# Laying the decay maxima of pairs 2 to 4 along a partition in a fused mLSTM cross-attention and mixture-of-experts kernel

## The chip, the cores and the metric

The kernel runs on one NeuronCore of a Trainium2 chip. The metric is the device time of one launch in microseconds (us). Engines are named as in the profile: PE (TensorE), DVE (VectorE), ACT (ScalarE), POOL (GpSimd) and SP (SyncE, which here only issues DMAs).

## What is computed

Eight sequences of 256 tokens with 128 features go through an attention layer with decay (8 heads of 16) and then through a layer of 16 routed experts and 2 shared ones.

```
log_f_cum = cumsum(log_sigmoid(fg))
log_D = where(ltr, log_f_cum[:, :, :, None] - log_f_cum[:, :, None, :] + ig[:, :, None, :], -inf)
max_log_D = max(log_D, axis=-1)
D = exp(log_D - max_log_D)
C = (q @ k.T / sqrt(dh)) * D
h = (C / (maximum(abs(sum(C)), exp(-max_log_D)) + 1e-6)) @ v
h_norm = (h - mean) / sqrt(var + 1e-5) * norm_w
x = x + h_norm
x = x + shared(layernorm(x)) + sum over the top 4 of gate * down(gelu(up(layernorm(x))))
```

With G = input gate minus the cumulated log forget gate and M = its running maximum, the exponent of D at query s and key t is G[t] - M[s] for each head.

## The kernel before

Each engine has its program written out by hand. The program is a run of slots, `for v in range(SLOTS)`, and an engine's order within a slot is the order of the calls in it. Slots 0 to 15 are the attention stage: `UNITS` = 16 units of four heads of one sequence; unit u belongs to pair u // 4, since sequences are handled two at a time (pairs i = 0 to 3 in the code, 1 to 4 in words), and r = v % 4 is the place of a slot in its pair. Slots 16 to 54 are the expert stage, 36 chunks of 128 hidden columns.

A unit passes through these steps, each on its engine: `exponents` (PE, L902 and L906) puts G[t] - M[s] of four heads into the two PSUM banks `pE`; `decay` (ACT, L644) takes the exponential into D; `causal` (POOL, L469) zeroes what lies above the diagonal; `products` (PE, L925) computes q k into `pQK`; `weigh` (DVE, L1265) multiplies both into C; `heads` (PE, L958, L962, L966) multiplies C with the values, together with the carried state. `pE` and `pQK` hold one unit each, D and C two. In slot v PE does `exponents(v + 1)`, `heads(v - 1)`, `products(v + 1)` in this order, and DVE starts with `weigh(v)`. So `products(v + 1)` waits for `weigh(v)`, and `weigh(v + 1)` for `products(v + 1)`, for `causal(v + 1)`, and for all that stands on DVE behind `weigh(v)`.

For the exponents the rows G and -M of 16 heads (rows 0 to 39 with a gap) are kept twice, as a value rounded to float32r (ACT, `high_rows`, L621 and L623) and its remainder (DVE, L1212 and L1217), stacked along the partitions in `Gst` and `Mst`. Four matmuls of 256 columns with `Gst` as weights and a selection of heads `sel` as the moving side lay G[t] along the queries, and four more with `sel` as weights and `Mst` as the moving side add -M[s].

Once per pair, the rows themselves are made. In slot r = 1 PE computes the next pair's gates (L860, L865) and ACT their softplus (`take_gates`, L606 to L612); in slot r = 2 DVE runs `gate_rows`: cumulated sum nF (L1200), G (L1205), running maximum M (L1208), remainders, and FM = M - nF (L1220); ACT then makes factors for the state (`query_factors`, `token_factors`). In slot r = 3 `turn_rows` on PE spreads these factors. Before the first unit of a pair PE runs three matmuls of 512 columns whose result nobody reads (`HOLD`, L895). The head norms of a sequence (`normalizers`, `scale_heads` on DVE, `square_heads` and `head_rstd` on ACT, `finish` on POOL) come in odd and even slots as the C of its two units is used up; `first_norm` (ACT, L584) normalises the pair after next in slot r = 3 and `take_queries` (ACT, L594) copies its queries in slot r = 0.

## Time and profile before

| | us |
|---|---|
| median of 3 runs | 156.68 |
| all runs | 156.68, 156.68, 166.64 |
| the profiled execution's own time | 157.9 |
| its span, first to last instruction | 156.1 |

| engine | busy us | share of the span |
|---|---|---|
| PE | 145.3 | 93% |
| DVE | 102.7 | 66% |
| ACT | 106.4 | 68% |
| POOL | 99.7 | 64% |

The mean granted TensorE clock is 0.989. The profiled execution lies 1.2 us above the median. A share is an average over both stages; the attention stage ends near 88 us.

### The profile page before, as it was taken

Reading aid. Unit: us, or ns where it says so; the run is one execution under the profiler, and the core shown is the slowest. Engines: PE = TensorE matmul, PEld = TensorE weight load, DVE = VectorE, ACT = ScalarE, POOL = GpSimd, SP = SyncE. Lnnn points to the kernel's source line nnn. Section 1 sums busy time; section 2 is a strip of 40 time slices with the busy share of each in tenths; the row PEclk is TensorE's granted clock in tenths of the full one; section 3 lists DMA queues with packets and bytes.
Section 4 is the critical chain, followed back from the end, with each engine's and each line's share of the span. In section 5 each row is a group of like instructions: output and inputs, shape, how many; then the busy total and the mean of one; then the engine's idle time right before and its main releaser. Section 6 shows DMA issues by size and latency. Waiting matters only on the chain.

```text
span 156.1 us, 3588 instructions
## 1 busy us (share of the span) xinstructions
PE 145.3 (93%) x1216; PEld 102.1 (65%) x1216; DVE 102.7 (66%) x323; ACT 106.4 (68%) x223; POOL 99.7 (64%) x101
## 2 busy tenths in 40 slices
...
GB/s 107 282 243 342 249 222 17 4 2 0 4 0 0 4 0 4 0 6 0 0 6 91 227 220 22 152 224 164 0 0 49 225 232 58 241 227 207 67 0 67
DMA packets 13234, 15.48 MB, mean 99 GB/s; under 512 B 1488, under 2 KB 7648, under 8 KB 13216
## 3 DMA queue, kind: packets, MB, share of 16 engines
...
q10 hardware_dynamic: 368, 0.43, 1.5%
...
## 4 chain that ended last, share of the span: by engine, by line
PE 65%; DVE 11%; ACT 10%; POOL 6%; issue 6%; DVEq 0%; ACTq 0%; POOLq 0%
PE pQK L925 8%; PE pE L1097 5%; PE pE L902 5%; PE pE L906 4%; POOL hrstd L499 4%; PE pH L962 3%; PE pH L966 3%; ACT x2hat L675 3%; PE pT L1070 3%; PE pH L958 2%; PE pE L1039 2%; DVE Mrow L1208 2%; PE pT L1071 2%; PE pT L1072 2%; PE pE L1041 2%
## 5 line engine op out<-in xcount | busy, mean ns | idle before, releaser
L469 POOL TENSOR_SCALAR_AFFINE_SELECT D<-D 128x1024 f32<-128x1024 f32 x16 | 18.3, 1141 | 27.8 <-ACT D L644 27.8
L1265 DVE TENSOR_TENSOR C<-pQK,D 128x1024 f32<-128x1024 f32 x16 | 19.5, 1218 | 4.5 <-PE pQK L925 2.7
L644 ACT ACTIVATE D<-pE 128x1024 f32<-128x1024 f32 x16 | 16.3, 1018 | 6.6 <-PE pE L906 6.5
L925 PE MATMUL pQK<-qT,keys 32*128 32x128 f32 x256 | 18.6, 283 | 1.0 <-DVE C L1265 1.0
L731 ACT ACTIVATE sel<-spares 128x512 fp32r<-128x512 f32 x27 | 16.9, 627 | 3.5 <-PE pT L1072 1.2
L925 PEld LDWEIGHTS pQK<-qT,keys 32*128 32x128 f32 x256 | 15.5, 186 | 4.4 <-issue 4.4
L526 POOL TENSOR_TENSOR Mst<-spares,sel 128x512 fp32r<-128x512 f32 x9 | 11.6, 1293 | 5.2 <-ACT sel L731 5.2
L1402 DVE TENSOR_TENSOR spares<-pQK,laid 128x512 f32<-128x512 f32 x12 | 8.1, 686 | 7.7 <-ACT pQK L721 7.7
L721 ACT ACTIVATE pQK<-pE 128x512 f32<-128x512 f32 x21 | 12.3, 584 | 1.1 <-DVE spares L1402 1.1
L902 PE MATMUL pE<-sel,Gst 128*128 128x256 f32 x64 | 11.8, 308 | 0.6 <-DVE Gst L1212 0.3
L526 POOL TENSOR_TENSOR sel<-spares,sel 128x512 fp32r<-128x512 f32 x9 | 11.6, 1290 | 0.9 <-ACT sel L731 0.8
L526 POOL TENSOR_TENSOR Gst<-spares,sel 128x512 fp32r<-128x512 f32 x9 | 11.6, 1288 | 0.8 <-ACT sel L731 0.7
L1039 PE MATMUL pE<-x2hi,up_hi 128*128 128x512 f32 x24 | 11.0, 458 | 0.9 <-ACT spares L721 0.4
L906 PE MATMUL pE<-Mst,sel 128*128 128x256 f32 x64 | 11.0, 295 | 0.0
L902 PEld LDWEIGHTS pE<-sel,Gst 128*128 128x128 f32 x64 | 8.8, 193 | 3.3 <-DVE Gst L1212 1.1
L1402 DVE TENSOR_TENSOR spares<-pQK,keys 128x512 f32<-128x512 f32 x8 | 5.5, 690 | 6.3 <-ACT pQK L721 6.3
L651 ACT ACTIVATE hT<-pH 128x256 f32<-128x256 f32 x16 | 6.1, 380 | 5.1 <-PE pH L966 4.8
L1041 PE MATMUL pE<-x2hi,up_lo 128*128 128x512 f32 x24 | 9.5, 395 | 0.0
L1040 PE MATMUL pE<-x2lo,up_hi 128*128 128x512 f32 x24 | 9.5, 394 | 0.0
L906 PEld LDWEIGHTS pE<-Mst,sel 128*128 128x128 f32 x64 | 9.1, 197 | 0.4 <-DVE Mst L1217 0.2
L1097 PE MATMUL pE<-D 128*128 128x512 f32 x10 | 7.3, 901 | 1.5 <-DVE D L1417 1.5
L675 ACT ACTIVATE x2hat<-x_sb,shift,rstd 128x128 f32<-128x128 f32 x16 | 6.8, 484 | 1.7 <-DVE shift L1327 1.7
...
## 6 DMA issues: line engine op xcount, KB each, us to landing
...
```

The source lines that it names most:

```text
L469: nc.gpsimd.affine_select(out=d, in_=d, pattern=[[0, UHEADS * TILES], [1, P]], compare_op=ALU.is_ge, fill=0.0, base=0, channel_multiplier= ...
L526: nc.gpsimd.tensor_tensor(gact_lo[n % 3], gact[n % 4], gact_hi[n % 3].bitcast(F32), ALU.subtract).then_inc(gact_lo_ready, 1)
L644: nc.scalar.activation(D[:, u % 2, :, :, :].rearrange("p h k s -> p (h k s)"), pE[:, :, :, :].rearrange("p h k s -> p (h k s)"), ACT.Exp). ...
L731: nc.scalar.activation(gact_hi[n % 3], gact[n % 4], ACT.Copy).then_inc(gact_hi_ready, 1)
L902: nc.tensor.matmul(pE[:, 2 * half:2 * half + 2, k, :], Gst[:, i % 2, k * P:(k + 1) * P], sel[:, r:r + 2, :], start=(k == 0), stop=False, s ...
L906: last = nc.tensor.matmul(pE[:, j, :, :], sel[:, bb * HEADS + q * UHEADS + j, :], Mst[:, i % 2, :], start=False, stop=True, skip_group_che ...
L925: last = nc.tensor.matmul(pQK[:, 2 * group + e, k, :], keys[rows, e, a + k * P:a + (k + 1) * P], qT[rows, i % 2, t:t + P], start=True, sto ...
L1039: nc.tensor.matmul(up_bank(n), up_hi[:, w], x2hi[:, t], start=True, stop=False)
L1041: nc.tensor.matmul(up_bank(n), up_lo[:, w], x2hi[:, t], start=False, stop=True).then_inc(up_in_psum, 1)
L1097: nc.tensor.matmul(up_bank(0), zeros[:, 0:P], zeros, start=True, stop=True)
L1265: nc.vector.tensor_tensor(C[:, u % 2, :, :, :].rearrange(flat), pQK[:, :, :, :].rearrange(flat), D[:, u % 2, :, :, :].rearrange(flat), ALU ...
L1402: nc.vector.tensor_tensor(gact[n % 4], gelu_bank(n), laid_gates(g, c), ALU.mult).then_inc(gact_ready, 1)
```

## The change

**Exponents.** From pair 2 on (`LAID_FROM` = 1), -M is no longer added by matmuls of its own. `sel` becomes `fan`, the selection of heads repeated for the two query tiles, with two spare rows, 40 and 41. SP copies the high part of M of a sequence's eight heads with one DMA into row 40 of `fan` and the remainder with another into row 41, four DMAs of 8 KB for a pair; rows 40 and 41 of `Gst` hold -1 from a memset at the start. Two matmuls of 512 columns then give G[t] - M[s] for four heads. Since both pairs' maxima use the same rows, the DMAs of a pair wait for the last exponents of the pair before (`E_in_psum`).

```diff
-F_STEP, G_STEP, M_STEP, NEGC_STEP, SUM_STEP, GATE_STEPS = 1, 2, 3, 4, 5, 5
+F_STEP, G_STEP, M_STEP, NEGC_STEP, SUM_STEP = 1, 2, 3, 4, 5
+LAID_FROM = 1
+GATE_BASE = [0, 5, 9, 13]
+HIGH_ROW, LOW_ROW = 40, 41
...
+        fan = sb("fan", [P, 2, HEADS, TILES, P], F32R)
...
+        fan_flat = fan[:, :, :, :, :].rearrange("p b h k s -> p (b h k s)")
...
+        pE_tiles = pE[:, :, :, :].rearrange("p h k s -> p (h k s)").rearrange("p (k h s) -> p k h s", k=TILES, h=UHEADS)
```

```diff
-                    for _ in range(HOLD):
-                        nc.tensor.matmul(up_bank(0), sel[:, 0, :], selflat[:, 0:PTOK], start=True, stop=True)
+                if bb == 0 and q == 0 and 0 < i < LAID_FROM:
+                    for _ in range(2 * HOLD):
+                        dense(i - 1, up_bank(0))
...
+                if i >= LAID_FROM:
+                    laid_exponents(u, b, q, i, bb)
+                    return
...
+            def laid_exponents(u, b, q, i, bb):
+
+                pe.wait_ge(late_split_G, i - LAID_FROM + 1)
+                pe.wait_ge(late_split_M, i - LAID_FROM + 1)
+                for _ in range(2 if u >= KEEP_FROM else 0):
+                    dense(i, up_bank(0))
+                pe.wait_ge(maxima_laid[i][bb], 16 * 2)
+                for k in range(TILES):
+                    last = nc.tensor.matmul(pE_tiles[:, k, :, :], Gst[:, i % 2, k * P:(k + 1) * P],
+                                            fan[:, bb, q * UHEADS:(q + 1) * UHEADS, k, :], start=True, stop=True)
+                last.then_inc(E_in_psum, 1)
+
+            def dense(i, bank):
+                nc.tensor.matmul(bank[:, 0:SEQ], Gst[:, i % 2, 0:P], Mst[:, i % 2, :], start=True, stop=True)
```

**Splits.** The remainders of G and M and the sum FM of pairs 2 to 4 move from DVE to POOL, into slot r = 1, ahead of the causal mask of the unit after next.

```diff
+            def lay_maxima(i):
+
+                def lay(bb, first, to):
+                    here = slice(first + LO * bb, first + LO * bb + HEADS)
+                    sp.dma_start(fan[to:to + 1, bb, :, :, :].rearrange("p h k s -> p h (k s)").bitcast(F32),
+                                 Mst[here, i % 2, :].bitcast(F32)).then_inc(maxima_laid[i][bb], 16)
+
+                sp.wait_ge(E_in_psum, 4 * i)
+                sp.wait_ge(sel_ready, 2)
+                sp.wait_ge(split_hi, 2 * i + 2)
+                lay(0, 0, HIGH_ROW)
+                sp.wait_ge(late_split_M, i - LAID_FROM + 1)
+                lay(0, ROW_LO, LOW_ROW)
+                lay(1, 0, HIGH_ROW)
+                lay(1, ROW_LO, LOW_ROW)
+
+            for i in range(LAID_FROM, PAIRS):
+                lay_maxima(i)
...
+            def late_splits(i):
+
+                pool.wait_ge(D_ready, 4 * i - 1)
+                pool.wait_ge(split_hi, 2 * i + 1)
+                nc.gpsimd.tensor_tensor(Gst[ROW_LO:BOTH, i % 2, :], Grow[:, :], Gst[0:SPAN, i % 2, :].bitcast(F32),
+                                        ALU.subtract).then_inc(late_split_G, 1)
+                pool.wait_ge(split_hi, 2 * i + 2)
+                nc.gpsimd.tensor_tensor(Mst[ROW_LO:BOTH, i % 2, :], Mrow[:, :], Mst[0:SPAN, i % 2, :].bitcast(F32),
+                                        ALU.subtract).then_inc(late_split_M, 1)
+
+            def late_sums(i):
+
+                pool.wait_ge(gate_steps, GATE_BASE[i] + M_STEP)
+                nc.gpsimd.tensor_tensor(FM[:, :], Mrow[:, :], nF[:, :], ALU.subtract).then_inc(late_sum, 1)
+
+            def fan_out(k):
+                nc.gpsimd.tensor_copy(fan[:, :, :, k, :],
+                                      selrow[:, :, :].unsqueeze(3).to_broadcast([P, 2, HEADS, P])).then_inc(sel_ready, 1)
```

**Order.** On PE the exponents of a new pair's first unit and `turn_rows` stand behind `heads` of slot r = 3; the gates stand in slot r = 0, ahead of the products. The three HOLD matmuls go; two matmuls of 256 columns (`dense`), whose result nobody reads, come in slots 5, 7, 9, 11 and 13.

```diff
+                fresh = r == 3 and LAID_FROM <= i + 1 < PAIRS
+                if 1 <= v and v + 1 < UNITS and not fresh:
                     exponents(v + 1)
...
-                if r == 1 and i + 1 < PAIRS:
-                    gates(i + 1)
+                if v == 0:
+                    gates(1)
                 if 1 <= v <= UNITS:
                     heads(v - 1)
+                if fresh:
+                    exponents(v + 1)
+                    turn_rows(i + 1)
+                if r == 0 and 1 <= i and i + 1 < PAIRS:
+                    gates(i + 1)
+                if v % 2 == 1 and 5 <= v < UNITS - 1:
+                    pe.wait_ge(hT_ready, v - 1)
+                    for _ in range(2):
+                        dense(i, pH[1])
                 if v + 1 < UNITS:
                     products(v + 1)
-                if r == 3 and i + 1 < PAIRS:
+                if r == 3 and i + 1 < LAID_FROM:
                     turn_rows(i + 1)
```

On ACT the softplus moves to the end of slot r = 0 and the high parts to r = 1; the head norm's square of slot r = 1 moves behind the decay of slot r = 2.

```diff
+                fresh = r == 3 and LAID_FROM <= i + 1 < PAIRS
+                if fresh:
+                    take_heads(v - 1)
+                    if v >= 7:
+                        head_rstd((v - 5) // 2)
                 if v + 1 < UNITS:
                     decay(v + 1)
...
-                if r == 1 and i + 1 < PAIRS:
-                    take_gates(i + 1)
-                if 1 <= v < UNITS:
-                    take_heads(v - 1)
                 if r == 0 and 1 <= i and i + 1 < PAIRS:
                     take_queries(i + 1)
+                if 1 <= v < UNITS and not fresh:
...
+                late_square = r == 2 and 1 <= i and i + 1 < PAIRS
+                if late_square:
+                    square_heads((v - 4) // 2)
                 if r == 3 and i + 2 < PAIRS:
                     first_norm(i + 2)
+                if r == 1 and i + 1 < PAIRS:
+                    high_rows(i + 1)
                 if r == 2 and i + 1 < PAIRS:
-                    high_rows(i + 1)
                     query_factors(i + 1)
...
+                if r == 0 and i + 1 < PAIRS:
+                    take_gates(i + 1)
```

On DVE `gate_rows` moves to slot r = 1, and the normalizers of that slot and the centring of the values to slot r = 2.

```diff
+                if i >= LAID_FROM:
+                    dve.wait_ge(gate_steps, base + M_STEP)
+                    nc.vector.tensor_scalar(negc[:, :], Mrow[:, P - 1:P], -1.0, None, ALU.mult).then_inc(gate_steps, 1)
+                    return
...
+            nc.vector.memset(Gst[32:64, :, :].bitcast(F32), -1.0).then_inc(minus_ones, 1)
...
-                if r == 2 and i + 1 < PAIRS:
+                if r == 1 and i + 1 < PAIRS:
                     gate_rows(i + 1)
...
+                if r == 2 and 1 <= i and i + 1 < PAIRS:
+                    normalizers((v - 4) // 2)
+                    scale_heads((v - 4) // 2)
+                    centre_values(i + 1)
                 if v % 2 == 0 and 4 <= v < UNITS:
```

In the expert stage the same tiles are laid elsewhere (`yT` and `res` lie in `vx`, the high parts in `fan`); its order is untouched.

The first place: PE from the products of unit 7 to those of unit 9, where pair 3 begins (unit 8 is its first; hT holds heads, pS is the bank of queries, gates and rows). Before:

```order
L895 MATMUL pE<-sel 128x512 x3
L902 MATMUL pE<-sel,Gst 128x2x128 x4
L906 MATMUL pE<-Mst,sel 128x256 x4
L979 MATMUL pT<-cst,hT 128x128 x4
L958 MATMUL pH<-C,vx 32x128 x4
L962 MATMUL pH<-qdec,state 64x128 x2
L966 MATMUL pH<-C,vx 32x128 x4
L925 MATMUL pQK<-qT,keys 128x128 x8
L880 MATMUL pS<-erow,spread 128x128 x2
L883 MATMUL pS<-cst,rowq 128x104 x2
```

Now:

```order
L1070 MATMUL pT<-cst,hT 128x128 x4
L1049 MATMUL pH<-C,vx 32x128 x4
L1053 MATMUL pH<-qdec,state 64x128 x2
L1057 MATMUL pH<-C,vx 32x128 x4
L994 MATMUL pE<-fan,Gst 128x512 x2
L953 MATMUL pS<-erow,spread 128x128 x2
L956 MATMUL pS<-cst,rowq 128x104 x2
L999 MATMUL pH<-Mst,Gst 128x256 x2
L1016 MATMUL pQK<-qT,keys 128x128 x8
```

The new pair's exponents went from the head of the slot to a place behind its heads, and the rows' factors from behind the products to ahead of them.

The second place: ACT from the softplus of a pair to its factors for the state (D the decay exponential, Gst and Mst the high parts, erow and rowq the factors). Before:

```order
L606 ACTIVATE soft<-pS,gbias 40x256
L608 ACTIVATE below<-pS,ngbias 40x256
L610 ACTIVATE soft<-soft 40x256
L612 ACTIVATE soft<-soft,one 40x256
L651 ACTIVATE hT<-pH 128x256
L570 ACTIVATE logvar<-mv,eps_ln 128x4
L575 ACTIVATE rstd<-logvar 128x4
L655 ACTIVATE hsq<-hc 128x256
L644 ACTIVATE D<-pE 128x1024
L651 ACTIVATE hT<-pH 128x256
L621 ACTIVATE Gst<-Grow 40x256
L623 ACTIVATE Mst<-Mrow 40x256
```

Now:

```order
L661 ACTIVATE soft<-pS,gbias 40x256
L663 ACTIVATE below<-pS,ngbias 40x256
L665 ACTIVATE soft<-soft 40x256
L667 ACTIVATE soft<-soft,one 40x256
L708 ACTIVATE D<-pE 128x1024
L715 ACTIVATE hT<-pH 128x256
L677 ACTIVATE Gst<-Grow 40x256
L679 ACTIVATE Mst<-Mrow 40x256
L625 ACTIVATE logvar<-mv,eps_ln 128x4
L630 ACTIVATE rstd<-logvar 128x4
L708 ACTIVATE D<-pE 128x1024
L715 ACTIVATE hT<-pH 128x256
```

The softplus now stands ahead of the decay of unit 4i + 2 instead of behind it, and the high parts one decay earlier.

## Rows read from the trace of the kernel before

**Rows 1.** Windows between C starts: PE, PEld, DVE, ACT, POOL busy, PEclk, DMA share, GB/s.

```profile
25.34:30.74 5.40, 5.26 (x62) 3.87 (x63) 5.20 (x11) 3.34 (x9) 1.09 (x1) 1.00 0.02 3
30.74:35.48 4.74, 4.74 (x57) 3.67 (x55) 2.92 (x10) 3.66 (x8) 1.09 (x1) 1.00 0.01 2
35.48:38.69 3.21, 3.18 (x50) 2.17 (x50) 2.81 (x12) 2.09 (x4) 1.09 (x1) 1.00 0.00 0
38.69:43.29 4.60, 4.60 (x65) 3.40 (x66) 4.19 (x9) 3.18 (x7) 2.31 (x3) 1.00 0.01 4
43.29:49.03 5.74, 5.60 (x65) 4.20 (x66) 5.54 (x11) 3.95 (x11) 2.25 (x3) 1.00 0.00 0
49.03:53.45 4.42, 4.42 (x54) 3.34 (x52) 2.92 (x10) 3.75 (x10) 2.61 (x4) 1.00 0.01 4
61.26:67.41 6.15, 5.74 (x69) 4.65 (x70) 5.02 (x11) 5.37 (x14) 4.15 (x4) 1.00 0.01 1
67.41:72.45 5.04, 5.04 (x58) 4.06 (x57) 3.51 (x12) 3.49 (x9) 3.75 (x4) 0.94 0.01 3
72.45:84.27 11.82, 11.49 (x153) 8.25 (x152) 8.82 (x39) 8.16 (x19) 9.89 (x13) 0.88 0.02 5
```

**Rows 2.** Chain of work: start, us until the next piece, engine, tile, line.

```profile
38.64 0.66 PE pE L902 x4
39.30 0.47 PE pE L906 x4
39.77 0.44 PE pT L979 x4
40.21 0.57 PE pS L860 x8
40.78 0.43 PE pS L865 x8
...
42.15 1.11 PE pQK L925 x16
...
71.79 0.87 PE pE L902 x4
...
74.22 0.62 PE pH L962 x4
...
78.43 0.36 PE pH L962 x4
...
113.26 0.24 PE pT L1071
```

**Rows 3.** Timeline of ACT, 37 to 53 us: start, duration, line, tiles.

```profile
37.90 0.59 ACT L594 ACTIVATE qT<-pS 128x512 f32<-128x512 f32 x1
...
44.43 1.02 ACT L644 ACTIVATE D<-pE 128x1024 f32<-128x1024 f32 x1 [0.21 <-PE pE L906]
...
50.88 1.64 ACT L584 ACTIVATE xhat<-x_sb,shift,rstd 128x128 f32<-128x128 f32 x4
```

**Rows 4.** Timeline of DVE and POOL: two scans for M, a remainder, a product of 256 columns.

```profile
13.38 0.68 DVE L1208 TENSOR_TENSOR_SCAN Mrow<-Grow 40x256 f32<-40x256 f32 x1
...
45.52 1.09 POOL L469 TENSOR_SCALAR_AFFINE_SELECT D<-D 128x1024 f32<-128x1024 f32 x1 [0.99 <-ACT D L644]
...
45.72 1.43 DVE L1208 TENSOR_TENSOR_SCAN Mrow<-Grow 40x256 f32<-40x256 f32 x1
47.18 0.42 DVE L1212 TENSOR_TENSOR Gst<-Grow,Gst 40x256 fp32r<-40x256 f32 x1
...
51.74 0.62 POOL L478 TENSOR_TENSOR y<-hc,hrstd 128x256 f32<-128x256 f32 x1
```

**Rows 5.** DMA issues with median us to landing; SP issuing eight.

```profile
keys<-ctx_cols SPq DMA_DIRECT2D x28, 32.0 KB, 3.7
...
gate_rows_hbm<-gate_rows_sb SPq DMA_DIRECT2D x4, 32.0 KB, 1.6
...
12.96 4.63 SPq L403 DMA_DIRECT2D keys<-ctx_cols  x8
```

More of the change, by code:

```diff
@@ L86, in build @@
         ident = const("ident")
-        sel = sb("sel", [P, ROWS, P], F32R)
+        spares = sb("spares", [P, 4 * PTOK])
         gwc = sb("gwc", [P, 64])
@@ L172, in build @@
         gact = [spare(k) for k in range(4)]
-        yT = [spare(4 + k) for k in range(2)]
-        res = [spare(6 + k) for k in range(2)]
-        gact_hi = [selflat[:, k * PTOK:(k + 1) * PTOK] for k in range(3)]
-        gact_lo = [selflat[:, 3 * PTOK:4 * PTOK], Gst[:, :, :].rearrange("p i s -> p (i s)"),
+        yT = [vx[:, 0, 2 * k:2 * k + 2, :, :].rearrange("p t h v -> p (t h v)") for k in range(2)]
+        res = [vx[:, 1, 2 * k:2 * k + 2, :, :].rearrange("p t h v -> p (t h v)") for k in range(2)]
+        gact_hi = [fan_flat[:, k * PTOK:(k + 1) * PTOK] for k in range(3)]
+        gact_lo = [fan_flat[:, 3 * PTOK:4 * PTOK], Gst[:, :, :].rearrange("p i s -> p (i s)"),
                    Mst[:, :, :].rearrange("p i s -> p (i s)")]
@@ L254, in build @@
         split_ready = sem("split_ready")
+        late_split_G = sem("late_split_G")
+        late_split_M = sem("late_split_M")
+        late_sum = sem("late_sum")
+        minus_ones = sem("minus_ones")
+        maxima_laid = [[sem(f"maxima_laid{i}_{bb}") for bb in range(2)] for i in range(PAIRS)]
         row_exps = sem("row_exps")
@@ L338, in build @@
         RESIDUAL = [s + 1 for s in TURN_Y]
-        WARM_UP, WARM_GATES, HOLD = 5, 3, 3
+        WARM_UP, WARM_GATES, HOLD, KEEP_FROM = 5, 3, 3, UNITS
         PIECES = 3
@@ L551, in _ @@
                     finish(FINISH[v])
-                if v % 2 == 1 and 5 <= v < UNITS:
+                if r == 1 and i + 1 < PAIRS:
+                    late_splits(i + 1)
+                    late_sums(i + 1)
+                    pool.wait_ge(late_split_M, i + 2 - LAID_FROM)
+                if r == 2 and 1 <= i and i + 1 < PAIRS:
+                    finish((v - 6) // 2)
+                elif v % 2 == 1 and 5 <= v < UNITS and not (r == 1 and i + 1 < PAIRS):
                     finish((v - 5) // 2)
+                if v == 0:
+                    fan_out(1)
                 for j in range(PAIRS):
@@ L809, in _ @@
                     first_rstd(i + 2)
-                if v % 2 == 1 and 3 <= v < UNITS - 1:
+                if v % 2 == 1 and 3 <= v < UNITS - 1 and not (r == 1 and i + 1 < PAIRS):
                     square_heads((v - 3) // 2)
@@ L815, in _ @@
                         second_norm(j, [2 * (v - NORM2[j]), 2 * (v - NORM2[j]) + 1])
-                if v % 2 == 0 and 4 <= v < UNITS:
+                if v % 2 == 0 and 4 <= v < UNITS and not late_square:
                     head_rstd((v - 4) // 2)
```

52 lines of the change are left out of this document (31 added, 21 removed).

## The prediction

> **What bounds the kernel now.** I read the attention stage first, cut at the starts of the product C, since that is where PE, DVE and the pair D/POOL meet. PE's records fill 97% or more of every stretch but one (5.74 of 6.15 us) [rows 1]: PE paces the stage, and DVE is never far behind (4.19 of 4.60 us, 5.54 of 5.74). The reader is to see three kinds of stretch. The short one (3.21 us, unit 4 to 5; the stretch from unit 8 to 9 repeats it) has little work on any engine. The one that holds a new pair's gates (4.60 us; again from unit 9 to 10) is full PE time. The long one before a new pair (5.40, 5.74 and 6.15 us) is where DVE is full too: the rows G and M, their remainders and FM are made there, and the new pair's exponents wait for them; three HOLD matmuls of 512 columns and a short idle time (5.40 - 5.26, 5.74 - 5.60, 6.15 - 5.74) are what PE does meanwhile. Then I read the chain for what a unit costs on PE: 0.66 + 0.47 = 1.13 us of exponents, 1.11 of products, 0.44 for the turned heads in every other slot, 0.57 + 0.43 for the gates once a pair, and three groups of heads like L962's 0.36, 1.08 in all [rows 2]. The expert stage that follows keeps its order; it moves with the end of the attention stage, so I take what the last C gains as the gain of the whole.
>
> **PE's part.** A unit's exponents go from eight matmuls of 256 columns to two of 512. A float32r matmul of 512 columns takes 0.24 us in a row of others [rows 2], so 1.13 becomes 0.48, twelve times: 0.65 x 12 = 7.8 us of PE time less. HOLD gives back 3 x 0.24 us three times, 2.2, and the idle beside it is 0.7 in all. The ten `dense` matmuls have half the columns, 0.12 each, 1.2 us. If PE alone set the pace the gain would be 7.8 + 2.2 + 0.7 - 1.2 = 9.5 us. That is the upper end, since the next engine is too near: DVE loses only three ops of 0.42 us a pair [rows 4], 3.8 us over three pairs.
>
> **The new places, stretch by stretch.** Each runs from the start of C of one unit to the next. I follow what ends last.
>
> Unit 2 to 3, 5.40 us [rows 1]. `gate_rows` has left it. What ends last now is POOL: the high part of M (ACT, as long as a remainder, 0.4), its remainder and FM on POOL, and only then the mask of unit 3, 1.09 us. POOL's price for 40 x 256 elements is not in the trace; 128 x 256 takes it 0.62 us and DVE takes 0.42 for the same shape [rows 4]. I take 0.65, since POOL's row is the nearer. 0.4 + 0.65 + 0.65 + 1.09 + 0.2 for hand-overs = 3.0. Gain 2.4. The mask of unit 3 stands behind both POOL ops, and DVE's C waits for the mask; that is the wait the change adds.
>
> Unit 3 to 4, 4.74 us. The new pair's exponents stand behind turned heads and heads: from the end of the products, 0.44 + 1.08 + 0.24 + 0.47 until the result is in PSUM, decay 1.02 [rows 3], mask 1.09 and 0.2 for hand-overs = 4.5, of which 0.3 lie before C of unit 3: 4.2. Gain 0.5. The DMAs run beside this. The first can go when the exponents of unit 3 are in PSUM, the second when the remainder of M is; SP issues eight DMAs in 4.63 us, 0.58 each, and 32 KB land in 1.6 us on quiet queues and 3.7 on full ones [rows 5]. These move 8 KB on quiet queues, so I take 1.6 + 0.6 = 2.2 us from the remainder of M. PE needs 3 us from there to the place where the exponents stand: hidden, with 0.8 us to spare. At 3.7 us it would be 1.3 late.
>
> Unit 4 to 5, 3.21 us. This one becomes longer. The gates now stand in it ahead of the products, and they wait for the queries, which ACT copies only behind `first_norm`, the square and the decay of unit 5. ACT's row: 1.64, 0.4 for 256 columns, 1.02 and 0.59 [rows 3], then gates 1.0 and products 1.16: 5.8 us, counted from the end of the decay of unit 4, which lies 1.2 ahead of its C: 4.6. Loss 1.4.
>
> Unit 5 to 6, 4.60 us. The gates are gone, `gate_rows` is here, the normalizers are not. DVE ends last: C 1.2, values 0.3, nF 0.7, G 0.5, M and its negative. M is the open term: 0.68 us alone, 1.43 with the mask on POOL beside it [rows 4]. I take 1.0, since the mask of unit 6 meets it in part: 3.9. Gain 0.7. Unit 6 to 7, 5.74 us: DVE has C, normalizers 1.1, centring 1.4 to 1.8, variance 0.3, and small ones 0.2: 4.3. Gain 1.4. Unit 7 to 8, 4.42: C, normalizers, rows and values 0.8: 3.1. Gain 1.3.
>
> The next pair repeats it: 8 to 9 loses 1.2 (less work queued ahead on ACT), 9 to 10 gains 0.6, 10 to 11 (6.15 us) comes down to 4.2, gain 1.9. Unit 11 to 12, 5.04 us, loses 0.9: there ACT has the second norm's 1.64 us and the copies of x2 between two decays, and `turn_rows` waits for those copies ahead of the products instead of behind them. Units 12 to 15, 11.82 us, have no new rows: PE saves 3 x 0.65 = 1.95, but DVE has 8.82 us of work in it, and about 10.7 with its gaps remains. Gain 1.1.
>
> **Sum.** 2.4 + 0.5 - 1.4 + 0.7 + 1.4 + 1.3 - 1.2 + 0.6 + 1.9 - 0.9 + 1.1 = 6.4 us. Against it stand the memset of -1 ahead of the first scan on DVE, bounded by zero and the 0.42 us of an op on 256 columns; I take 0.3, as nothing hides it there. The larger toll is TensorE's clock. It is granted at 2.4 GHz but for one fall to 1.2 GHz near 72 us (0.94 and 0.88 in the means) [rows 1], and before that fall PE ran its longest run of narrow matmuls (turned heads, heads, products, rows, logits) without an exponent group. In it the exponents of L902 took 0.87 us against 0.66 and L962 0.62 against 0.36 [rows 2]. The change takes most of the wide float32r columns out of the stage, so I expect more such falls. A unit at the low clock costs about 0.3 for exponents and 0.55 for heads; on three to four of twelve units, half of it hidden behind DVE, that is 1.2 us. The bounds: no further fall, 0; all units, below. 6.4 - 0.3 - 1.2 = 4.9. The profiled execution took 157.9 us, so 153.0 for the like of it; its median stands 1.2 lower, at 156.68, so **151.8 us**, 3.1% less.
>
> **What the skill says to two of these terms.** The row first: the scan for M took 1.43 us where POOL's mask had started 0.2 us earlier, and 0.68 elsewhere [rows 4]. The Trainium skill ("SBUF — State Buffer", section "SBUF: two separate sides") says that a VectorE op with two SBUF inputs and a GpSimd op lock a shared port pair against each other for the whole instruction. The trace agrees: the wait for the mask's end, 0.9 us, and then about half the scan. By that rule alone each of the nine ops moved to POOL holds up a DVE op, which is the third rival below; the sum by the rows has 0.3 us a pair for it.
>
> **Rivals.** *The clock stays low* (the slower side). Mechanism: HOLD and more than half of the exponents' columns are gone, and what remains of PE's work in the stage is mostly narrow. Price: 0.85 us a unit for exponents and heads by the rows above; for products, gates and turned heads no row at the low clock exists, so 0 to 0.65 more. PE's work from unit 4 to 8 would be 17.97 - 4 x 0.65 - 0.7 - 0.1 + 0.5 = 15.1 us at the full clock, my four stretches there sum to 15.9, so 0.2 us a unit is covered. 0.65 to 1.3 us a unit, twelve units, 8 to 15 us, against a gain of 6.1: 158.5 to 166, middle 162. It decides from about seven low units of twelve. For it: the one fall in the trace. Against it: all other stretches hold 1.00. The Trainium skill ("TensorE: Matmul & The Clock Gate", section "What's actually happening") tells that half clock is the default and that activity releases it.
>
> *The DMAs come late.* At 3.7 us instead of 1.6 the first exponents of each pair, its decay and its C are 1.3 to 1.5 us late; with a queue wait on top, up to 2.5. Three pairs: 4 to 6 us, and most of the gain is gone: 155 to 157.5. Against it: the queues are empty from 25 to 80 us (share 0.00 to 0.02 [rows 1]).
>
> *POOL holds DVE up.* The nine ops on POOL start beside C, the normalizers or the centring, and each blocks one of them as the mask blocked the scan for M [rows 4]: 9 x 0.65 = 5.9 us at the worst, half of it if every second one does: 154.5 to 157.5. Against it: C kept its 1.2 us in units where the mask of the next ran beside it.
>
> *PE alone.* ACT's and DVE's queues turn out to have slack where I chained them, chiefly in the stretch from unit 4 to 5: the gain goes towards 9 us: 147.5 to 149.5.
>
> **How the numbers follow.** Forecast (149.5 to 154): 0.50. PE alone: 0.18. DMAs late, 155 to 157.5: 0.10. POOL before DVE, 154.5 to 157.5: 0.10. Clock low, 158 to 166: 0.12. A measurement of this kernel tells about 2% from no change, so 153.5 and 159.8 are the marks. Faster: 0.18 and nine tenths of 0.50, 0.62 with rounding; slower than 159.8: 0.09; the rest, 0.29, within. The range takes in the DMA and POOL cases and most of PE alone, and leaves the low clock out: 148.0 to 158.0.
>
> **What would show it.** Exponents: two records of pE 0.24 apart. C from unit 2 to 3 near 3 us, released by POOL. PE idle ahead of the gates in slots 4 and 8, released by ACT's qT. No wait of PE on a DMA of `fan`. Three to four units at half clock between 30 and 75 us. The last C near 78 to 80 us instead of 84.27. The sum is wrong if PE waits for `fan`, if the granted clock is 0.5 over more than half the stage, or if the mask behind POOL's splits holds C up in the later pairs too.

## The result, and the profile after

The changed kernel takes 0.973 of the time of the one before, 95% interval 0.9705 to 0.9761: 2.7% faster. Forecast were 3.1% and 151.8 us. Both kernels have quick executions and slow ones, and the ratio compares the quick: 152.25, 152.30 and 152.81 us against 156.40, 156.68 and 156.68 before. The other three of each took 154.74, 155.34 and 155.42 us after, and 162.44, 162.47 and 166.64 before. The profiled execution of the changed kernel is the one of 155.42 us (span 153.7): the granted clock of TensorE fell to 1.2 GHz for 13 us in it (mean 0.956); the three above have means of 0.997 to 0.999. The stretches from unit 12 on are therefore shown a second time, from the kernel of e5_memset_early, which has the same instructions in that place and was profiled at the full clock.

The stretches between C starts, after, from unit 2 to 12 one by one and then from 12 to 15 (columns as in [rows 1]):

```profile
24.99:28.42 3.43, 3.43 (x60) 2.33 (x58) 3.40 (x7) 2.96 (x8) 2.88 (x4) 1.00 0.05 12
28.42:32.27 3.85, 3.85 (x45) 2.63 (x38) 3.41 (x9) 2.66 (x6) 1.09 (x1) 1.00 0.02 4
32.27:36.60 4.33, 4.33 (x67) 2.67 (x66) 2.81 (x12) 3.84 (x10) 1.09 (x1) 1.00 0.00 0
36.60:40.30 3.70, 3.70 (x45) 2.57 (x46) 3.54 (x6) 2.71 (x6) 1.65 (x2) 1.00 0.02 4
40.30:45.40 5.10, 4.82 (x72) 2.94 (x72) 4.96 (x11) 3.63 (x10) 4.87 (x7) 1.00 0.03 6
45.40:48.81 3.41, 3.37 (x28) 2.23 (x26) 3.27 (x9) 3.38 (x9) 2.02 (x4) 1.00 0.00 0
48.81:52.88 4.07, 3.93 (x65) 2.65 (x66) 2.82 (x12) 3.46 (x10) 2.50 (x3) 1.00 0.02 4
52.88:57.13 4.25, 4.25 (x47) 2.76 (x48) 4.06 (x8) 3.97 (x9) 1.46 (x2) 1.00 0.02 4
57.13:62.13 5.00, 4.66 (x74) 3.12 (x74) 4.86 (x10) 4.86 (x12) 4.92 (x6) 1.00 0.03 8
62.13:67.42 5.29, 5.29 (x54) 3.69 (x55) 3.45 (x12) 3.66 (x10) 5.13 (x7) 0.89 0.00 2
67.42:81.85 14.43, 14.10 (x122) 9.12 (x122) 8.66 (x38) 7.27 (x17) 10.19 (x13) 0.57 0.02 5
```

The last two of them in e5_memset_early:

```profile
61.94:67.24 5.30, 5.30 (x60) 3.82 (x64) 3.46 (x11) 3.67 (x10) 5.14 (x7) 1.00 0.01 2
67.24:78.72 11.48, 8.91 (x123) 6.21 (x122) 8.59 (x38) 7.77 (x19) 10.15 (x13) 1.00 0.05 9
```

And the end of the second, on POOL and DVE:

```profile
76.59 1.00 POOL L550 TENSOR_TENSOR down_lo<-down_sb,down_hi 128x384 fp32r<-128x384 f32 x1
77.53 1.10 POOL L498 TENSOR_SCALAR_AFFINE_SELECT D<-D 128x1024 f32<-128x1024 f32 x1
...
78.72 1.23 DVE L1372 TENSOR_TENSOR C<-pQK,D 128x1024 f32<-128x1024 f32 x1 [2.55 <-POOL D L498]
```

The long stretches of [rows 1] are gone (5.40, 5.74 and 6.15 us became 3.43, 5.10 and 5.00), the short one has grown (3.21 to 4.33). PE still has 92% or more of each stretch up to unit 12, but not from there on at the full clock: 8.91 of 11.48 us. There POOL has the most work, 10.15 us, and DVE waits 2.55 us for POOL's mask ahead of the last C. C of unit 12 starts at 67.42 us instead of 72.45, and the last C at 81.85 in this execution, at 67.42 + 11.48 = 78.9 with the full clock, instead of 84.27; behind it the expert stage takes 71.85 us to the end of the span, 71.83 before.

The chain of work, after (start, us, piece; compare [rows 2]):

```profile
11.50 0.48 DVE Gst L1554
...
29.30 0.66 PE pE L994 x2
...
35.46 1.09 PE pQK L1016 x16
...
38.73 0.43 PE pH L999 x2
```

A unit's exponents take 0.66 us, not the 0.48 that I forecast; before it was 0.66 + 0.47. Two dense matmuls take 0.43, not 0.24. The memset is on the chain with 0.48.

The timeline of DVE and POOL, after, in the stretches that missed:

```profile
27.02 1.48 DVE L1338 SCALAR_TENSOR_TENSOR vx<-vmean,ctx_sb 128x512 f32<-128x512 f32 x1
...
41.44 0.70 DVE L1282 SCALAR_TENSOR_TENSOR shift<-mv,rstd 128x4 f32<-128x4 f32 x1
...
43.91 1.24 DVE L1338 SCALAR_TENSOR_TENSOR vx<-vmean,ctx_sb 128x512 f32<-128x512 f32 x1
...
60.11 1.76 DVE L1338 SCALAR_TENSOR_TENSOR vx<-vmean,ctx_sb 128x512 f32<-128x512 f32 x1
```

```profile
41.40 0.72 POOL L571 TENSOR_TENSOR FM<-Mrow,nF 40x256 f32<-40x256 f32 x1
42.11 1.09 POOL L498 TENSOR_SCALAR_AFFINE_SELECT D<-D 128x1024 f32<-128x1024 f32 x1
43.17 0.62 POOL L507 TENSOR_TENSOR y<-hc,hrstd 128x256 f32<-128x256 f32 x1
43.87 0.73 POOL L512 TENSOR_TENSOR y<-y,cst 128x256 f32<-128x256 f32 x1
44.67 1.07 POOL L517 TENSOR_TENSOR x_sb<-y,x_sb 128x256 f32<-128x256 f32 x1
```

POOL is busy without a gap through the stretch from unit 6 to 7, and DVE's operations beside it are long: the centring vx 1.24 and 1.76 us (1.48 in the stretch from unit 2 to 3, beside a mask of POOL), and `shift`, on four elements a partition, 0.70 us. With POOL idle the centring takes 0.69 us (e6_splits_dve, k3_centre_early below); between two operations of POOL `shift` took 0.15.

The clock in the profiled execution, by the microsecond (columns as in [rows 1]):

```profile
65.00:66.00 1.00, 1.00 (x9) 1.00 (x10) 0.39 (x2) 0.00 (x0) 1.00 (x2) 1.00 0.03 8
66.00:67.00 1.00, 1.00 (x18) 0.42 (x17) 0.45 (x2) 0.47 (x2) 1.00 (x2) 0.64 0.00 0
67.00:68.00 1.00, 1.00 (x16) 0.39 (x12) 0.58 (x1) 1.00 (x2) 0.92 (x3) 0.50 0.00 0
...
79.00:80.00 1.00, 1.00 (x19) 0.48 (x20) 0.45 (x2) 1.00 (x3) 0.00 (x0) 0.53 0.12 23
80.00:81.00 1.00, 1.00 (x18) 0.63 (x20) 0.08 (x1) 1.00 (x3) 0.33 (x1) 1.00 0.09 27
```

The clock is 2.4 GHz up to 66 us, 1.2 GHz from there to 79.5, and 2.4 again. The fall costs 14.43 - 11.48 = 2.95 us.

### The profile page after: what moved, and what is told of

Same layout as the page of the kernel before. It is cut to its first block, busy times and chain, and to the rows that moved or that the text cites. A ratio compares the mean times of both kernels' runs of the same rounds, so it can differ in the third digit from the quotient of the medians.

```text
span 153.7 us, 3486 instructions
## 1 busy us (share of the span) xinstructions
PE 143.0 (93%) x1145; PEld 95.8 (62%) x1145; DVE 101.5 (66%) x315; ACT 106.4 (69%) x223; POOL 107.6 (70%) x111
## 4 chain that ended last, share of the span: by engine, by line
PE 53%; POOL 13%; DVE 11%; ACT 11%; issue 7%; DMA 3%; DVEq 0%; ACTq 0%; POOLq 0%
PE pQK L1016 8%; POOL hrstd L528 4%; DMA x_sb<-x 3%; PE pE L994 2%; PE pT L1161 2%; ACT fan L795 2%; PE pH L1053 2%; PE pH L1057 2%; PE pE L1130 2%; PE pT L1162 2%; PE pT L1163 2%; PE pH L1049 2%; PE pE L1131 2%; PE pE L1132 2%; PE pT L1070 2%
## 5 line engine op out<-in xcount | busy, mean ns | idle before, releaser
L1016 PE MATMUL pQK<-qT,keys 32*128 32x128 f32 x256 | 20.4, 302 | 0.5 <-DVE C L1372 0.4
L795 ACT ACTIVATE fan<-spares 128x512 fp32r<-128x512 f32 x27 | 16.9, 626 | 3.4 <-PE pT L1163 1.2
L555 POOL TENSOR_TENSOR Mst<-spares,fan 128x512 fp32r<-128x512 f32 x9 | 11.6, 1290 | 5.2 <-ACT fan L795 5.1
L708 ACT ACTIVATE D<-pE 128x1024 f32<-128x1024 f32 x12 | 12.2, 1014 | 0.5 <-PE pE L994 0.5
L555 POOL TENSOR_TENSOR fan<-spares,fan 128x512 fp32r<-128x512 f32 x9 | 11.6, 1289 | 0.9 <-ACT fan L795 0.9
L555 POOL TENSOR_TENSOR Gst<-spares,fan 128x512 fp32r<-128x512 f32 x9 | 11.6, 1290 | 0.8 <-ACT fan L795 0.7
L994 PE MATMUL pE<-fan,Gst 128*128 128x512 f32 x24 | 9.8, 494 | 0.0
L1053 PE MATMUL pH<-qdec,state 32*64 32x128 f32 x64 | 7.5, 313 | 0.0
L1130 PEld LDWEIGHTS pE<-x2hi,up_hi 128*128 128x128 f32 x24 | 4.5, 188 | 4.7 <-issue 4.0
L1049 PE MATMUL pH<-C,vx 128*32 128x128 f32 x128 | 7.4, 307 | 0.0
```

Of the source, the lines that this page charges most:

```text
L555: nc.gpsimd.tensor_tensor(gact_lo[n % 3], gact[n % 4], gact_hi[n % 3].bitcast(F32), ALU.subtract).then_inc(gact_lo_ready, 1)
L708: nc.scalar.activation(D[:, u % 2, :, :, :], pE_tiles.rearrange("p k h s -> p h k s"), ACT.Exp).then_inc(exp_done, 1)
L795: nc.scalar.activation(gact_hi[n % 3], gact[n % 4], ACT.Copy).then_inc(gact_hi_ready, 1)
L994: last = nc.tensor.matmul(pE_tiles[:, k, :, :], Gst[:, i % 2, k * P:(k + 1) * P], fan[:, bb, q * UHEADS:(q + 1) * UHEADS, k, :], start=Tru ...
L1016: last = nc.tensor.matmul(pQK[:, 2 * group + e, k, :], keys[rows, e, a + k * P:a + (k + 1) * P], qT[rows, i % 2, t:t + P], start=True, sto ...
L1130: nc.tensor.matmul(up_bank(n), up_hi[:, w], x2hi[:, t], start=True, stop=False)
```

## The experiments

Twelve kernels ran. Each was timed beside the kernel before; ratios are against that, with 95% intervals, and "clock" is the mean granted clock of an execution.

### What the exponents are worth

**e3_old_exps.** All of the change but the exponents:

```diff
                 for k in range(TILES):
-                    last = nc.tensor.matmul(pE_tiles[:, k, :, :], Gst[:, i % 2, k * P:(k + 1) * P],
-                                            fan[:, bb, q * UHEADS:(q + 1) * UHEADS, k, :], start=True, stop=True)
+                    for half in range(2):
+                        h0 = q * UHEADS + 2 * half
+                        nc.tensor.matmul(pE[:, 2 * half:2 * half + 2, k, :], Gst[:, i % 2, k * P:(k + 1) * P],
+                                         fan[:, bb, h0:h0 + 2, 0, :], start=(k == 0), stop=False, skip_group_check=True)
+                for j in range(UHEADS):
+                    last = nc.tensor.matmul(pE[:, j, :, :], fan[:, bb, q * UHEADS + j, 1, :],
+                                            Mst[:, i % 2, :], start=False, stop=True, skip_group_check=True)
```

> The changed kernel's order, splits on POOL and late gates are kept; only the exponents of pairs 2 to 4 are formed again by eight matmuls of 256 columns (no maxima laid by DMA; the selector of the maxima has negated ones). Theory A, the exponents pay: in the trace of after a unit's exponents take 0.66 us against 1.13 before, 0.47 a unit, 5.6 us over twelve; where PE ends last (about eight of the twelve stretches) this comes back as time: 3 to 5 us slower than after, 155 to 157, so the order alone is worth next to nothing. Theory B, the order pays and the exponents are hidden behind DVE and ACT: within 1 us of after, 152 to 153.5.

Measured: 154.85, 154.90, 154.93 and 156.89 us, ratio 0.9883 (0.979 to 0.9977). At a clock of 0.994 and more the kernel before takes 156.7, this one 154.9, the changed one 152.3. So the new order with POOL's splits brings 1.8 us, the new exponents 2.6. Theory A has the larger part right but not the size (3 to 5 us expected), and says too little for the order; theory B is wrong.

**e2_exps_twice.** `for k in 2 * list(range(TILES))` in place of `for k in range(TILES)`.

> The two wide matmuls of a unit's exponents in pairs 2 to 4 are issued twice over (same result): 24 more matmuls of 512 columns. If PE ends last nearly everywhere: 12 x 0.48 = 5.8 us slower than after. If DVE, POOL and ACT set half of the stretches: 2 to 3.5 us slower. If PE has slack all over: under 1 us. It may also keep TensorE's clock up, which would show as no stretch at half clock near 66 to 80 us.

Measured: 154.77, 154.85, 155.14 and 156.83 us, ratio 0.9872 (0.9794 to 0.995), 2.5 us more than the changed kernel. The chain of work, a unit's four matmuls:

```profile
31.45 1.13 PE pE L994 x4
```

Four take 1.13 us where two take 0.66: a further pair costs 0.47, 0.235 each, which is the price I had forecast, and the group costs 0.2 on top in both. What makes up these 0.2 us no run here shows. Twelve units are 12 x 0.47 = 5.6 us of PE time, and both experiments turn 5.6 us of it into 2.5 to 2.6 us of the end: PE's time counts by a little under a half, as the middle one of the three cases expected. The windows tell where. In the stretches from unit 3 to 6 every 0.47 comes back whole (4.30, 4.79 and 4.16 us here against 3.85, 4.33 and 3.70), from unit 6 to 7 none of it does (4.75 against 5.10).

```profile
30.58:34.88 4.30, 4.30 (x47) 3.01 (x40) 3.41 (x9) 2.65 (x6) 1.09 (x1) 1.00 0.01 4
34.88:39.67 4.79, 4.79 (x69) 3.05 (x68) 2.84 (x13) 3.97 (x10) 1.09 (x1) 1.00 0.00 0
39.67:43.83 4.16, 4.16 (x47) 2.94 (x48) 3.91 (x7) 2.69 (x6) 1.77 (x2) 1.00 0.02 4
43.83:48.58 4.75, 4.75 (x72) 3.02 (x72) 4.61 (x10) 3.34 (x9) 4.05 (x6) 1.00 0.03 7
```

### DVE's part, and the clock

**e6_splits_dve.** `late_splits` and `late_sums` leave POOL; in `gate_rows`, behind M:

```diff
+                    dve.wait_ge(split_hi, 2 * i + 1)
+                    nc.vector.tensor_tensor(Gst[ROW_LO:BOTH, i % 2, :], Grow[:, :], Gst[0:SPAN, i % 2, :].bitcast(F32),
+                                            ALU.subtract).then_inc(late_split_G, 1)
                     nc.vector.tensor_scalar(negc[:, :], Mrow[:, P - 1:P], -1.0, None, ALU.mult).then_inc(gate_steps, 1)
+                    nc.vector.tensor_tensor(FM[:, :], Mrow[:, :], nF[:, :], ALU.subtract).then_inc(late_sum, 1)
+                    dve.wait_ge(split_hi, 2 * i + 2)
+                    nc.vector.tensor_tensor(Mst[ROW_LO:BOTH, i % 2, :], Mrow[:, :], Mst[0:SPAN, i % 2, :].bitcast(F32),
+                                            ALU.subtract).then_inc(late_split_M, 1)
```

> The two remainders and FM of pairs 2 to 4 go back to DVE, all else as in after. Theory A, POOL's ops hold DVE up (centring 1.24 to 1.76 us against 0.69 alone, shift 0.70 against 0.15, a scan for M 0.89 against 0.68) and POOL's queue ends last near 54 to 67 us: DVE's 3 x 3 x 0.42 = 3.8 us are more than half given back: within 1 us of after on either side. Theory B, POOL is a free engine here and DVE the bound: 2 to 4 us slower, 154.5 to 156.5.

Measured: ratio 1.0651 (1.0571 to 1.073), 167.6 and 167.7 us at a clock of 0.907 and 0.902, 170.94 at 0.876; the execution profiled took 178.57 at 0.813. Neither theory had this. PE's timeline there, and the clock by the microsecond:

```profile
26.10 0.43 PE L1053 MATMUL pH<-C,vx 128*32 128x128 f32 x8
27.64 1.16 PE L1012 MATMUL pQK<-qT,keys 32*128 32x128 f32 x16 [1.12 <-DVE C L1375]
```

```profile
26.00:27.00 1.00, 0.52 (x12) 0.16 (x8) 0.97 (x2) 1.00 (x3) 0.32 (x1) 1.00 0.04 8
27.00:28.00 1.00, 0.36 (x6) 0.39 (x8) 1.00 (x4) 0.96 (x3) 0.77 (x1) 1.00 0.04 8
28.00:29.00 1.00, 1.00 (x17) 0.88 (x15) 0.97 (x2) 0.00 (x0) 0.00 (x0) 0.86 0.05 12
29.00:30.00 1.00, 1.00 (x10) 0.65 (x11) 1.00 (x2) 0.00 (x0) 0.00 (x0) 0.50 0.10 21
```

DVE reaches C of unit 2 at 26.27 us, 1.3 later than in after, PE waits 1.12 us for it, and just over a microsecond later the clock falls. It stays at 1.2 GHz into the stretch from unit 4 to 5 (PE full all that time), and falls again behind two waits of 0.84 and 0.38 us (stretch from unit 6 to 7, PE 3.38 of 4.60 us). With POOL idle beside it, the centring of pair 2 takes 0.69 us here and 1.48 in after.

**e6h_dve_hold.** The same, and five `dense(i, pS)` ahead of the products of units 3 and 7.

> As the kernel with the remainders and FM back on DVE (it took 169 us), and beside that five dense matmuls of 256 columns ahead of the products of units 3 and 7, the places where PE stood idle 1.12 us (waiting for C) before its clock fell. Theory A, the idle let the clock fall and the low clock was the cost: the clock holds and the time comes back to 152.5 to 155 us. Theory B, DVE's 3.8 us of extra work was the cost and the clock only a companion: 160 us or more also at full clock. Theory C, the fall comes from elsewhere: clock still at 0.9 or lower, 165 or more.

Measured: ratio 1.0068 (1.0032 to 1.0104), 157.51 to 158.49 us at a clock of 0.978 to 0.989, in six of ten executions; the other four took 165.79 to 166.14 us at 0.904 to 0.917. PE's timeline in the same place, and ahead of the products of unit 11, where no dense matmuls were added:

```profile
26.78 0.85 PE L995 MATMUL pS<-Mst,Gst 128*128 128x256 f32 x5
27.96 1.16 PE L1012 MATMUL pQK<-qT,keys 32*128 32x128 f32 x16 [0.34 <-DVE C L1379]
...
63.85 1.59 PE L1012 MATMUL pQK<-qT,keys 32*128 32x128 f32 x16 [3.22 <-DVE C L1379]
```

Where the clock holds, ten matmuls that nobody reads bring back 10 us; without them none of four executions was above 0.907. That six of ten against none of four is more than chance is likely, not proven. Between the theories: the clock was the larger cost (A), and what remains above the changed kernel, 5 us less about 1 for the clock (157.9 at 0.989 against 156.7 at 1.00 for the kernel before), is DVE's own (B), 4 us. In the profile the stretches that end in the C of units 2, 6 and 10 are 1.3, 1.2 and 3.1 us longer than in after, the last because the three operations meet POOL there (0.98, 1.04 and 1.20 us instead of 0.42), and the ones behind them give part of it back (2.86 instead of 3.43 us from unit 2 to 3, 4.08 instead of 5.00 from 10 to 11). So the splits' move to POOL is worth 4 us by DVE's time, and 10 more where the clock falls without it.

**e1_no_dense.** The ten dense matmuls of the odd slots are left out.

> The ten dense matmuls in the odd slots are left out (their result is read by nobody). Theory A, they only cost PE time: five groups of 0.43 us, of which PE ends last in three or four: 1 to 2 us faster than after, 150.5 to 151.5, with the granted clock as in after. Theory B, they hold the clock: without them more of the stage is at half clock, mean clock at or below 0.95 in most runs, and the time rises by 2 to 6 us.

Measured: 151.91, 154.10, 154.46 and 155.97 us at clocks of 0.989, 0.978, 0.955 and 0.934; ratio 0.972 (0.9601 to 0.9839). The best is 0.3 us under the changed kernel's best, not 1 to 2, although it has a short fall, behind 1.37 us in which PE waits for C ahead of the products of unit 13; none of four executions kept the full clock, three of six did with the matmuls. With so few that is a hint in favour of theory B and no proof.

### Places in the order

**e4_fan_late.** `lay(0, ROW_LO, LOW_ROW)` stands last of a pair's four DMAs.

> The second of the four DMAs of a pair's maxima, which the pair's first exponents wait for, is issued last: 2 x 0.63 us later. Theory A, the DMAs are hidden with more than 1.3 us to spare: same as after, 152.3 at full clock, no wait of PE on a DMA of fan. Theory B, slack 0.8 us as I estimated: PE waits about 0.5 us three times, 1 to 1.5 us slower, and the wait may let the clock fall.

Measured: 153.41 us at a clock of 0.989, 156.78, 162.06 and 172.50 at 0.956, 0.925 and 0.850; too uneven for a ratio. PE's timeline of the profiled one, at the exponents of unit 4:

```profile
29.92 0.71 PE L994 MATMUL pE<-fan,Gst 128*128 128x512 f32 x2 [0.42 <-DMA fan<-Mst]
```

Put off by 2 x 0.63 = 1.27 us, the DMA is 0.42 late in pair 2 and not late in pairs 3 and 4 (3.42 and 5.32 us for the stretches to units 8 and 12, 3.41 and 5.29 in after). So the slack is 0.85 us in pair 2 and over 1.27 in the others.

**e9_gates_behind.** `gates(i + 1)` of slots 4 and 8 stands behind `products(v + 1)`.

> In slots 4 and 8 the gates of the new pair stand behind the products of the next unit instead of ahead, all else as in after. C of units 5 and 9 can start 0.9 us earlier (1.5 and 1.2 us of DVE's wait in the trace of after). If that stretch is a real loss of the change: up to 1.5 us faster. If the gates are then late for ACT's softplus and the scan on DVE in the next slot, it comes back there: same or 1 to 2 us slower, and a wait of DVE in slot 5 or an idle of PE may let the clock fall.

Measured: ratio 1.0114 (1.0068 to 1.0161), 158.54 to 159.47 us at clocks of 0.923 to 0.946. DVE's timeline:

```profile
39.12 0.68 DVE L1303 TENSOR_TENSOR_SCAN nF<-below,soft 40x256 f32<-40x256 f32 x1 [1.41 <-ACT soft L667]
39.84 0.48 DVE L1308 SCALAR_TENSOR_TENSOR Grow<-pS,gbias,nF 40x256 f32<-40x256 f32 x1
40.35 1.49 DVE L1311 TENSOR_TENSOR_SCAN Mrow<-Grow 40x256 f32<-40x256 f32 x1
```

C of unit 5 comes 0.9 us sooner (3.40 us from unit 4 instead of 4.33), but the scan waits 1.41 us for ACT's softplus, then meets POOL, and unit 6 comes 5.72 us after unit 5 instead of 3.70. From C of unit 1 to C of unit 12, all at the full clock, the profiled execution is 1.0 us slower than e5_memset_early (47.40 against 46.42 us); the rest of the 6 us is the clock, which is at 1.2 GHz from 72 to 95 us, behind 1.28 us in which PE waits for C. The stretch that grows from 3.21 to 4.33 is the price of the gates standing where the rows are in time.

### Towards a better kernel

**e5_memset_early.** The memset of -1 stands ahead of `first_stats(1)`.

> The memset of -1 stands ahead of first_stats(1) instead of between below and the first scan, where it takes 0.48 us of the chain (11.50 to 12.02). DVE stands idle 1.1 us later on, so if the toll is real: the first C starts 0.5 us earlier and the end comes 0.5 us earlier, 151.8. If something else ends last there (POOL's norm, PE), no change.

Measured: 151.85 us at a clock of 0.998, 153.87 at 0.966, 157.48 and 157.62 at 0.945; too uneven for a ratio. From the start of FM on DVE to the first scan it is 0.99 us instead of 1.49 (10.81 to 11.80, and 10.53 to 12.02): the toll is 0.5 us of DVE's chain, and it goes. What of it reaches the end lies within the spread of these executions.

**e8_weights_late.** POOL's remainder of x2 and the weights' remainders stand a slot later (slot and pieces):

```diff
+        LOW_AT = {9: (0,), 11: (1,), 12: (2,), 13: (3,), 14: (4, 5)}
```

> On POOL the remainder of x2 and the second to fifth remainders of the weights stand one slot later, behind the mask of unit 12 (the sixth keeps its slot). In the trace of after C of unit 12 waits 0.9 us for that mask, which stands behind 2.4 us of these. If POOL's queue is what ends last there: C of unit 12 starts 0.9 us or more earlier, 0.5 to 1.5 us faster in all. If PE's products come next anyway or the work only comes back one slot on: no change.

Measured: 153.34 us at a clock of 0.983, 154.94 and 155.41 at 0.962, 157.11 at 0.953, ratio 0.9854 (0.9766 to 0.9942). C of unit 12 comes 4.30 us after that of unit 11 instead of 5.30, but the next takes 4.84 us instead of 4.20, and no execution kept the full clock.

**k1_hold12.** The memset early, and four `dense(i, pS)` in slot 12, where PE waits 1.0 us for C in e5_memset_early.

> The memset of -1 early (as tried alone), and four dense matmuls more in slot 12, ahead of the products of unit 13, where PE waits 1.0 us for C at the full clock, shortly before the falls near 66 to 73 us. If idle time of PE there is what lets the clock fall: clock 0.99 or more in most runs, and the time 151.8 or less in them. If the fall comes from the narrow matmuls ahead (logits, heads): falls as often as in after.

Measured: ratio 0.9679 (0.963 to 0.9728); 151.53, 151.81, 151.90 and 151.98 us at a clock of 0.999 and more, 153.49 and 153.98 at 0.985 and 0.966. Four of six keep the clock, three of six in after: fewer falls perhaps, not none. In the profiled one (153.49 us) PE waits 0.33 us instead of 1.00 ahead of the products of unit 13, and the clock falls only near 79 us, behind a wait of 1.14 us for ACT.

**k2_weights_hold13.** The memset early, `LOW_AT` as above, five dense matmuls in slot 13.

> The memset early and POOL's remainders one slot later (both as tried alone), and five dense matmuls instead of two ahead of the products of unit 14, where PE waited 1.1 us in that kernel before its clock fell. If the idle time is the cause: full clock in most runs, and the 0.8 us gained at C of unit 12 is kept: 151 us. If not: 153 to 155, falls in most runs as before.

Measured: ratio 0.9753 (0.9701 to 0.9806); 152.25 and 152.47 us at the full clock, 153.82 to 155.38 in the other four. Even at the full clock the 0.8 us at unit 12 is not kept: POOL's work only moves into the next stretches.

**k3_centre_early.** As k1_hold12, and the centring of pairs 3 and 4 moves:

```diff
                     scale_heads((v - 4) // 2)
-                    centre_values(i + 1)
...
+                if r == 0 and 1 <= i and i + 1 < PAIRS:
+                    centre_values(i + 1)
```

> As the kernel with the memset early and four dense matmuls in slot 12, and the centring of the values of pairs 3 and 4 (vmean, vx) moved from slots 6 and 10, where POOL's queue is full and it takes 1.9 and 2.4 us, to the end of slots 4 and 8, where DVE waits 1.5 and 1.2 us for PE's products and POOL does little. If DVE beside POOL is what ends last in the stretches from unit 6 to 7 and 10 to 11 (5.1 and 5.0 us): they come down to PE's own 4.8 and 4.7 us, 0.6 us faster than without, 151.2 at full clock. If C of units 5 and 9 is held up by it: no change. If the shorter waits only move PE's idle and the clock falls: 153 or more.

Measured: ratio 0.963 (0.9572 to 0.9688), 151.13 to 152.49 us, all six executions at a clock of 0.985 or more. DVE's timeline and two windows of it:

```profile
35.42 0.69 DVE L1342 SCALAR_TENSOR_TENSOR vx<-vmean,ctx_sb 128x512 f32<-128x512 f32 x1
...
51.98 0.69 DVE L1342 SCALAR_TENSOR_TENSOR vx<-vmean,ctx_sb 128x512 f32<-128x512 f32 x1
```

```profile
39.99:43.80 3.81, 3.52 (x54) 2.26 (x58) 3.22 (x8) 2.81 (x8) 3.66 (x6) 1.00 0.03 6
...
47.89:52.59 4.70, 4.70 (x67) 2.99 (x68) 4.09 (x15) 4.02 (x11) 3.05 (x4) 1.00 0.00 0
```

The centring takes 0.69 us twice, where it was 1.24 and 1.76, and the stretch from unit 6 to 7 falls from 5.10 to 3.81; from unit 7 to 9, 8.79 us instead of 7.48 take it back; units 10 to 12 repeat it and keep 0.4 us (9.86 instead of 10.30). So DVE beside POOL did set the pace of these two stretches, further down than PE's 4.8 and 4.7 us expected, but what follows takes most of it back. It is 3.7% faster than the kernel before and the fastest here; against k1_hold12 the intervals overlap, so that it is the faster of the two is not shown.

## Why the prediction held, and where its steps did not

**The total.** At the full clock the gain is 156.7 - 152.3 = 4.4 us where 4.9 was forecast. The steps behind it fared as follows, in us, the last two with e5_memset_early's full clock:

| stretch | forecast | measured |
|---|---|---|
| 2 to 3 | 3.0 | 3.43 |
| 3 to 4 | 4.2 | 3.85 |
| 4 to 5 | 4.6 | 4.33 |
| 5 to 6 | 3.9 | 3.70 |
| 6 to 7 | 4.3 | 5.10 |
| 7 to 8 | 3.1 | 3.41 |
| 8 to 9 | 4.4 | 4.07 |
| 9 to 10 | 4.0 | 4.25 |
| 10 to 11 | 4.2 | 5.00 |
| 11 to 12 | 5.9 | 5.30 |
| 12 to 15 | 10.7 | 11.48 |
| sum | 52.3 | 53.9 |

In the profiled execution of before these stretches took 58.93 us. Forecast was a gain of 6.4, measured are 5.0: the sum is 1.4 us short (1.6 by the rounded rows of the table). That the total missed by only 0.5 has other reasons. The clock toll of 1.2 us that I set against the sum is not there in the executions that count. The step of 1.2 us from 153.0 to 151.8 should then not have been taken whole either: before takes 157.9 us at a clock of 0.989 and 156.7 at 1.00, so the step is before's own fall near 72 us, and my stretches had been counted from the execution with that fall in it. Toll and step cancel, and leave 157.9 - 6.4 + 0.3 = 151.8. Against this 152.3 us were measured: 1.4 more in the stretches, 0.65 less ahead of them (C of unit 2 starts at 24.99 instead of 25.34 us, where the memset was to make it 0.3 later), and 0.25 less that no row here assigns. The total is near the mark in good part by luck.

**The price of the exponents** was mis-sized: 0.48 us a unit forecast, 0.66 measured, so PE saves 5.6 us and not 7.8. In [rows 2] the first four matmuls take 0.66 us and the second four 0.47. I read 0.24 for 512 columns off the expert stage's unbroken row and took the group as two of these. The 0.2 us that a group costs beside its matmuls stays when the group shrinks. The dense matmuls missed the same way: 0.43 for two, 0.24 forecast. "PE alone", at 9.5 us, was out of reach on that ground already.

**From unit 2 to 3** I named the mask behind POOL's splits as what ends last. The mask ends at 27.95, but C starts at 28.42 behind DVE's own centring, 1.48 us long; DVE is busy 3.40 of 3.43 us. The number is 0.4 off, the releaser was wrong. POOL had a hand in it all the same: the mask starts 0.16 us ahead of the centring, which takes 1.48 us beside it instead of 0.69; in e6h_dve_hold, without POOL beside the centring, the stretch takes 2.86 us.

**From unit 4 to 5** the number was near (4.6 and 4.33), the mechanism was not: I had PE idle ahead of the gates and released by ACT's queries. PE has no idle time in it; its own queue of exponents, turned queries, heads, gates and products fills the 4.33 us. From unit 8 to 9 PE is idle 0.14 us.

**From unit 6 to 7 and 10 to 11** lie two of the three large misses, 0.8 us each: POOL beside DVE. I had moved POOL's masks, remainders and `finish` into the stretch in which DVE centres the values, but gave the centring 1.4 to 1.8 us with the mean added to it; with its mean it takes 1.9 and 2.4. k3_centre_early and e6_splits_dve show the same operation at 0.69 us with POOL idle. The Trainium skill ("SBUF — State Buffer", section "SBUF: two separate sides") has the shared port locked for the whole of an operation; the trace agrees in direction, `shift` on four elements taking 0.70 us beside POOL and 0.15 alone. My reading of the scan for M in [rows 4] was loose here: behind the mask's end it took 0.54 us, four fifths of its 0.68 alone and not half. The third rival was thus a real force, up to 1.6 us in these two stretches, though its case (154.5 us and more) did not come about, and k3_centre_early shows that only about 0.4 of it reaches the end.

**From unit 12 to 15** lies the third, 0.8 us (10.7 and 11.48). I had DVE's 8.82 us with its gaps end last. It is POOL: without the fall of the clock DVE waits 2.55 us for the mask of unit 15, which stands behind `finish` and a remainder of the weights on POOL, 10.15 us of work in 11.48. PE's saving of 1.95 us there did not come back as time: e3_old_exps, with the old exponents, takes 11.49 us for the same stretch.

**The clock** was mis-sized in both directions. Forecast were three to four low units in every execution at 1.2 us in all, half hidden. Measured: none where the time is best, and one fall of 13 us over units 12 to 15 where it comes, at 2.95 us, with little hidden. What I had as the cause, narrow matmuls, is not the whole of it. In after the clock held through the narrow work of every stretch up to 66 us. It fell in e6_splits_dve behind 1.12 us in which PE waited, in e1_no_dense behind 1.37, in e4_fan_late behind 1.03 and in e9_gates_behind behind 1.28; filling the wait of e6_splits_dve with dense matmuls brought the clock from 0.90 to 0.98 and more in six of ten executions. The Trainium skill ("TensorE: Matmul & The Clock Gate", section "What's actually happening") has activity release the clock, which agrees. The low-clock rival therefore exists, at 167.6 us, and PE's idle time is one way to it. Not every such wait does it: e5_memset_early has 1.00 us of idle time ahead of the products of unit 13 and kept 2.4 GHz. And the narrow matmuls are not ruled out: the falls in the profiled executions of before (72 us) and after (66 us) came behind more than 5 us of full PE time that ended in logits of 16 columns, with an exponent group begun. The two kernels with more float32r columns in their exponents, e2_exps_twice and e3_old_exps, kept 0.987 or more in all eight executions, where after fell to 0.967 or less in three of six; but PE also waits less in them, so they don't tell the two causes apart. No run tests the shape of the columns alone, and what decides between executions of one kernel stays open.

**The DMAs** held: slack 0.8 us forecast, 0.85 measured in pair 2 by putting one off, and no wait of PE on `fan` in after. The two terms behind the slack, 2.2 us to land and 3 us until PE needs them, were not measured one by one. POOL's operation on 40 x 256 elements takes 0.73 us, 0.65 forecast. The memset costs 0.5, 0.3 forecast.
